# A whole decoder on one core: another order of TensorE's work in two attention stages

### Which function is being tuned?

```python
# L2_attn: 16 heads of 16, one shared key/value head, softmax inside blocks of 64 tokens
qb = q.reshape(B, H, n, ws, hd); kb = k.reshape(B, n, ws, hd); vb = v.reshape(B, n, ws, hd)
attn = softmax(einsum('bhnwd,bnud->bhnwu', qb, kb) * SCALE)
out = einsum('bhnwu,bnud->bhnwd', attn, vb)
...
# L3_xattn: 4 heads of 64, every token looks at the 1024 tokens and at 154 context rows (some masked)
attn = einsum('bhid,bhjd->bhij', qn, kn)          # j runs over 154 + 1024
attn = softmax(where(full_mask, attn, -max))
out = einsum('bhij,bhjd->bhid', attn, v)
```

### Which lines change?

In Perceiver attention the value products of groups 0 and 1 (and of 2 and 3), which are those of the two heads, become one run in which the heads alternate. Turns and scores are issued in another order: turns 0 and 1, the next unit's first scores, the products of groups 2 and 3 of the unit before, turns 2 and 3, the remaining scores, the product of group 4 of the unit before, turn 4, the products of groups 0 and 1. Groups 0, 1 and 2 are copied by VectorE and 3 and 4 by ScalarE (before: 0, 2, 4 and 1, 3), and VectorE inverts and stores after its maxima. In block attention the spreading product is issued right behind the scores and one tile later (t-4), and VectorE scales between the maximum and the subtraction of its iteration.

```diff
--- before.py
+++ after.py
@@ -1344,15 +1344,15 @@
                     for c in range(CH):
                         mm = pe.matmul(b_of(t)[:, ts(c, P)], spread[:, c, :], inv[:, t % 2, :], start=True, stop=True, skip_group_check=True)
                     mm.then_inc(spread_out, 1)
-                for t in range(TT + 3):
+                for t in range(TT + 4):
                     if t < TT:
                         scores(t)
+                    if t >= 4:
+                        spread_sums(t - 4)
                     if 1 <= t <= TT:
                         turn(t - 1)
                     if 2 <= t <= TT + 1:
                         products(t - 2)
-                    if t >= 3:
-                        spread_sums(t - 3)
 
             @block.scalar
             def _(act):
@@ -1376,6 +1376,11 @@
                     if t < TT:
                         dve.wait_ge(s_ready, 2 * F * (t + 1))
                         dve.tensor_reduce(top[:, t % 2], s_all, AX.X, ALU.max).then_inc(topped, 1)
+                    if t >= 4:
+                        dve.wait_ge(spread_out, t - 3)
+                        x = qT[:, :, ts(t - 4, P)]
+                        dve.tensor_tensor(x, b_of(t - 4).rearrange("p (c q) -> p c q", c=CH), x, ALU.mult).then_inc(stored, 1)
+                    if t < TT:
                         dve.wait_ge(topped, t + 1)
                         if t >= 2:
                             dve.wait_ge(turned, 2 * (t - 1))
@@ -1385,10 +1390,6 @@
                         if t >= 5:
                             dve.wait_ge(spread_out, t - 4)
                         dve.reciprocal(inv[:, (t - 3) % 2, :], r_of(t - 3)).then_inc(inverted, 1)
-                    if t >= 4:
-                        dve.wait_ge(spread_out, t - 3)
-                        x = qT[:, :, ts(t - 4, P)]
-                        dve.tensor_tensor(x, b_of(t - 4).rearrange("p (c q) -> p c q", c=CH), x, ALU.mult).then_inc(stored, 1)
 
 
 def block_window_attention(k):
@@ -2059,7 +2060,7 @@
     NU = TT * CH
     PARTS = 6
     G, SLOTS = 5, 6
-    by_act = (False, True, False, True, False)
+    by_act = (False, False, False, True, True)
     with k.sublayer(name) as (sb, sem):
         prob, ctx_prob, rests = sb("prob", [P, 2, 2, T]), sb("ctx_prob", [P, 2, 2, P]), sb("rests", [P, 2, 2, 32])
         probT = sb("probT", [P, SLOTS, 4, P])
@@ -2086,7 +2087,8 @@
             blocks = 4 if g < 4 else 3
             e.wait_ge(turned, m + 1)
             if m >= SLOTS:
-                e.wait_ge(pv_ready, m - SLOTS + 1)
+                old = m - SLOTS
+                e.wait_ge(pv_ready, old + 2 if old % G in (0, 2) else old + 1)
             return copy(probT[:, m % SLOTS, 0:blocks, :], k.ps[5 + m % 2][:, 0:blocks * P].rearrange("p (x q) -> p x q", x=blocks))
 
         with nc.Block() as block:
@@ -2121,19 +2123,24 @@
                         mm = pe.transpose(bank[0:64, ds(2 * P, P)], rests[:, n % 2].rearrange("p e n -> p (e n)"), k.ident[:])
                     mm.then_inc(turned, 1)
 
-                def multiply(n, g):
-                    t, c, m = n // CH, n % CH, n * G + g
-                    if c == 0 and g == 0 and t:
+                def multiply(n, b):
+
+                    t, c, m = n // CH, n % CH, n * G + 2 * b
+                    if c == 0 and b == 0 and t:
                         pe.wait_ge(stored, t)
                     wait_taken(pe, m)
-                    for x in range(4) if g < 4 else range(2):
-                        e = g % 2 if g < 4 else x
-                        j = g // 2 * 4 + x if g < 4 else TTB
-                        mm = pe.matmul(o_bank[64 * e:64 * e + 64, ts(c, P)], v[:, t // TTB, j, ds(c * P + 64 * e, 64)], probT[:, m % SLOTS, x, :],
-                                       start=g < 2 and x == 0, stop=False, tile_position=(0, 64 * e), skip_group_check=True)
-                    if g == 4:
-                        mm = pe.matmul(o_bank[:, ts(c, P)], vr[:, t // TTB, c, :], probT[0:64, m % SLOTS, 2, :], start=False, stop=True, skip_group_check=True)
-                    mm.then_inc(pv_ready, 1)
+                    if b < 2:
+                        wait_taken(pe, m + 1)
+                    for x in range(4 if b < 2 else 1):
+                        for e in range(2):
+                            slot, at, j = ((m + e) % SLOTS, x, 4 * b + x) if b < 2 else (m % SLOTS, e, TTB)
+                            mm = pe.matmul(o_bank[64 * e:64 * e + 64, ts(c, P)], v[:, t // TTB, j, ds(c * P + 64 * e, 64)], probT[:, slot, at, :],
+                                           start=b == 0 and x == 0, stop=False, tile_position=(0, 64 * e), skip_group_check=True)
+                            if b < 2 and x == 3:
+                                mm.then_inc(pv_ready, 1)
+                    if b == 2:
+                        pe.matmul(o_bank[:, ts(c, P)], vr[:, t // TTB, c, :], probT[0:64, m % SLOTS, 2, :], start=False, stop=True,
+                                  skip_group_check=True).then_inc(pv_ready, 1)
 
                 def turn_inv(t):
                     pe.wait_ge(inv_ready, t + 1)
@@ -2146,27 +2153,24 @@
                 for n in range(NU + 1):
                     if n < NU:
                         turn(n, 0)
-                    if n + 1 < NU:
-                        scores(n + 1, 0)
+                        turn(n, 1)
+                        if n + 1 < NU:
+                            scores(n + 1, 0)
                     if n:
-                        multiply(n - 1, 3)
+                        multiply(n - 1, 1)
                     if n < NU:
-                        turn(n, 1)
+                        turn(n, 2)
+                        turn(n, 3)
+                        if n + 1 < NU:
+                            scores(n + 1, 1)
+                            scores(n + 1, 2)
                     if n:
-                        multiply(n - 1, 4)
+                        multiply(n - 1, 2)
                         if n % CH == 0:
                             turn_inv(n // CH - 1)
                     if n < NU:
-                        turn(n, 2)
-                        if n + 1 < NU:
-                            scores(n + 1, 1)
+                        turn(n, 4)
                         multiply(n, 0)
-                        turn(n, 3)
-                        if n + 1 < NU:
-                            scores(n + 1, 2)
-                        multiply(n, 1)
-                        turn(n, 4)
-                        multiply(n, 2)
 
             @block.scalar
             def _(act):
@@ -2196,11 +2200,11 @@
                 exponentials(0)
                 for n in range(NU + 1):
                     if n < NU:
-                        take(act, act.copy, n, 1).then_inc(taken_a, 1)
+                        take(act, act.copy, n, 3).then_inc(taken_a, 1)
                     if n and n % CH == 0:
                         take_scale(n // CH - 1)
                     if n < NU:
-                        take(act, act.copy, n, 3).then_inc(taken_a, 1)
+                        take(act, act.copy, n, 4).then_inc(taken_a, 1)
                     if n + 1 < NU:
                         exponentials(n + 1)
 
@@ -2239,20 +2243,19 @@
                     maxima(0, b)
                 for n in range(NU + 1):
                     if n < NU:
-                        if n % CH == CH - 1:
-                            invert(n // CH)
                         take(dve, dve.tensor_copy, n, 0).then_inc(taken_v, 1)
+                        take(dve, dve.tensor_copy, n, 1).then_inc(taken_v, 1)
                     if n + 1 < NU:
                         maxima(n + 1, 0)
-                    if n and n % CH == 0:
-                        store(n // CH - 1)
                     if n < NU:
                         take(dve, dve.tensor_copy, n, 2).then_inc(taken_v, 1)
                     if n + 1 < NU:
                         maxima(n + 1, 1)
                         maxima(n + 1, 2)
-                    if n < NU:
-                        take(dve, dve.tensor_copy, n, 4).then_inc(taken_v, 1)
+                    if n < NU and n % CH == CH - 1:
+                        invert(n // CH)
+                    if n and n % CH == 0:
+                        store(n // CH - 1)
 
 
 def perceiver_attention(k):
```

### Where does the old version spend its time?

How to read it: one execution, slowest core, us unless ns; L and a number is a source line. 1 busy time by engine, 2 the same in 40 slices (tenths; PEclk the granted TensorE clock), 3 DMA queues, 4 the chain that set the end, 5 groups by cost and what they waited for, 6 DMA issues and landing times. The chain is left out here.

```text
span 6090.6 us, 63799 instructions
## 1 busy us (share of the span) xinstructions
PE 3566.7 (59%) x20010; PEld 2310.4 (38%) x20012; DVE 3148.8 (52%) x10041; ACT 1166.3 (19%) x3167; POOL 595.7 (10%) x372
## 2 busy tenths in 40 slices
PE   3640110110113884996778868356799495768997
PEld 1220000000001454885477835134445262444665
DVE  1219999999995472113255648655300103744452
ACT  1100000000001350221200028422111010322441
POOL 0001211211210002002042200000000202000000
PEclk7875555555556796998866669567698696889998
DMA  1020101101100003443000000000000232000000
GB/s 59 32 77 17 33 17 33 33 18 32 33 18 20 11 2 155 172 177 117 0 7 7 0 12 3 17 6 5 2 35 0 80 109 44 2 13 1 1 1 29
DMA packets 233710, 217.78 MB, mean 36 GB/s; under 512 B 179144, under 2 KB 213530, under 8 KB 228955
## 3 DMA queue, kind: packets, MB, share of 16 engines
q1 hardware_dynamic: 219226, 114.86, 6.8%
q0 software_dynamic: 14208, 99.63, 4.6%
HBM read 171.45 MB, written 42.99 MB: 35 GB/s over the span
## 5 line engine op out<-in xcount | busy, mean ns | idle before, releaser
L3499 PE MATMUL psum<-L0s_read,L0s_pick 128*32 128x512 f32 x256 | 148.1, 744 | 1337.0 <-POOL L0s_read L3477 1337.0
L3499 PEld LDWEIGHTS psum<-L0s_read,L0s_pick 128*32 128x32 f32 x256 | 32.5, 133 | 1452.5 <-issue 1452.5
L3531 DVE TENSOR_TENSOR L0s_t<-L0s_hist,L0s_jin 128x64 f32<-128x64 f32 x1024 | 314.3, 307 | 90.1 <-POOL L0s_add L3468 27.5
L3532 DVE TENSOR_TENSOR L0s_t<-L0s_hist,L0s_jin 128x64 f32<-128x64 f32 x1024 | 318.0, 311 | 0.0
L3511 ACT ACTIVATE L0s_out<-psum 32x512 f32<-32x512 f32 x32 | 18.8, 586 | 1507.7 <-PE psum L3499 1507.7
L2609 PE MATMUL psum<-L0f_xc,L0f_w 128*128 128x256 f32 x1344 | 300.6, 382 | 8.7 <-DMA L0f_w<-in_L_ffn_experts,L0f_experts 8.7
L3538 DVE TENSOR_TENSOR L0s_t<-L0s_jin,L0s_ts 128x64 f32<-128x64 f32 x1024 | 293.8, 287 | 0.0
L3540 DVE TENSOR_TENSOR L0s_hist<-L0s_t 128x64 f32<-128x64 f32 x1024 | 256.9, 251 | 35.2
L3536 DVE TENSOR_TENSOR L0s_t<-L0s_t,L0s_add 128x64 f32<-128x64 f32 x1024 | 274.4, 268 | 0.0
L2609 PEld LDWEIGHTS psum<-L0f_xc,L0f_w 128*128 128x128 f32 x1344 | 255.4, 192 | 43.3 <-issue 9.0
L2651 DVE TENSOR_TENSOR L0f_inner_h<-psum,L0f_gated 128x256 f32<-128x256 f32 x168 | 71.3, 424 | 365.9 <-ACT L0f_gated L2629 365.8
(11 more groups left out here) (813 smaller groups left out, 7697.5 us busy)
## 6 DMA issues: line engine op xcount, KB each, us to landing
L2f_w<-in_L_ffn_eW POOLq DMA_DIRECT2D x16, 1024.0 KB, 8.6
L0s_jin<-L0a_rows_decay SPq DMA_DIRECT2D x64, 128.0 KB, 2.9
L0s_jin<-L0a_rows_akn SPq DMA_DIRECT2D x64, 128.0 KB, 3.2
L0s_jin<-L0a_rows_kn SPq DMA_DIRECT2D x64, 128.0 KB, 3.4
L0s_jin<-L0a_rows_v SPq DMA_DIRECT2D x64, 128.0 KB, 3.3
L0f_slot_rows<-L0f_slots_zero SPq DMA_DIRECT2D x6, 1024.0 KB, 8.7
L0f_x<-L0f_slot_rows SPq DMA_DIRECT2D x24, 256.0 KB, 9.4
L0f_out_rows<-L0f_y SPq DMA_DIRECT2D x24, 256.0 KB, 9.6
```

The lines of the kernel that those rows point to most:

```text
L3499: mm = pe.matmul(k.ps[half][:BH, :], pick[:], read[:, ts(half, HALF), c, :], start=c == 0, stop=c == KD - 1)
L3531: dve.tensor_tensor(t_a[:], prev, row(1), ALU.mult).then_inc(step, 1)
L3532: dve.tensor_tensor(t_b[:], prev, row(0), ALU.mult).then_inc(step, 1)
```

### How fast was the old version?

| | before |
|---|---|
| median of 3 runs | 6098.27 us |
| the profiled execution, its own time | 6092.37 us |
| span of the profile | 6090.6 us |
| mean granted TensorE clock | 0.748 of full |
| PE busy | 3566.7 us (59%) |
| VectorE (DVE) busy | 3148.8 us (52%) |
| ScalarE (ACT) busy | 1166.3 us (19%) |
| GpSimd (POOL) busy | 595.7 us (10%) |
| block attention, first to last exponential | about 4100 to 4203 us of the span |
| Perceiver attention, first to last value product | 5573.2 to 5913.4 us of the span |

### What happened to the run time?

Run time went down by 1.6%.

The changed kernel takes 5996.69 us (median of 4 runs, 5992.27 to 5998.81) against 6096.91 us before: ratio 0.9836, 95% interval 0.9819 to 0.9853. That is 100 us less. The profiled execution took 5992.27 us.

The account below looks back on a forecast made before the run. Perceiver attention was taken as bound by TensorE, block attention by a chain between two engines (TensorE and VectorE). The sum was 6098 - 38 (Perceiver) - 25 (block) = 6035 us, range 6003 to 6064 us.

Parts of the forecast that it names:

- alternating products of the two heads overlap: Perceiver attention: both heads' value products share a step where they alternate; eight take 1.1 instead of about 2.1 us.
- What is lost again to new waits in Perceiver attention: Perceiver attention: new waits on ScalarE and for the store take back 0.8 us a unit, 26 us.
- the wait for the store: Perceiver attention: a wait in every second unit, counted within the 0.8 us a unit taken back.
- the chain over ScalarE: Perceiver attention: turn 4, copy, first exponential and three hand-overs make 1.7 us, against 1.0 us of TensorE products.
- The 64 us for the overlap: Perceiver attention: 1.0 us saved twice a unit, 64 us over 32 units if TensorE stays the bound.
- block attention is one closed chain: Block attention: bound by a chain between two engines; TensorE waits 3.03 us for the scaling, VectorE 4.61 us for scores.
- The length of an iteration after the change: Block attention: about 5.3 us a tile at the mixed clock, against near 7.8 us; 25 us gained.
- The other side of the forecast, 6105 us: Products do not overlap in the long run: Perceiver attention loses about 32 us, block attention gains 25; no separate chance.

### Why the prediction fell short

The prediction was 6035 us, from 38 us less in Perceiver attention and 25 us less in block attention. The kernel took 5996.7 us instead of 6096.9 us, outside the range; the direction and both places were right, and two terms of the sum were too small. The main cause of the measured outcome is twofold. In Perceiver attention, bound by TensorE, two runs of four value products, one for each head, became one run of eight that takes as long as four did (1.09 us); the stage went from 357.4 to 301.8 us. In block attention, bound by a chain through TensorE and VectorE, the scaling and the spreading product left that chain, and the granted clock rose with it; the stage went from 123.5 to 77.7 us.

**That alternating products of the two heads overlap: right, with a cause that was too narrow.** The prediction read from one pair of products, 0.44 us against 1.09 us for four of one head, that a pair costs one step, and took eight alternating products for 1.1 us. They take 1.09 us. But it put the whole gain down to the alternation. With the runs joined and nothing else changed in order, each still one head after the other, the stage fell from 357.4 to 319.5 us: 38 us from joining. Alternating within that run brought 12 us more, and the new order of turns and scores the last 6. That last split depends on the order: alternating took 23 us off TensorE's busy time, of which 11 came back as waits in the old order, while in the new order it brought 22.6 us of time (324.4 to 301.8).

A joined run of one head after the other took 1.58 us, for its second half starts while the first is still in the array (6 records in a tenth of a microsecond at that place, 3 elsewhere; 6 to 8 throughout when they alternate). The Trainium skill, "TensorEngine Tiling (Array Packing)", section "Tiling Modes", says that different tiles can load weights and multiply in parallel, and that a change of the tiling mode drains the engine. With the first point the trace agrees. An estimate of the two shares comes from the starts of the records. Within a run of one head they are 0.11 us apart, and from the last one to the next turn it is 0.20 us. From its start to the start of what follows, one run of four products takes 1.02 us and a joined run of eight, one head after the other, 1.51 us, which is 0.52 us less than two. The second half starts 0.49 us after the first, 0.43 us before it would have come in line, and the other 0.09 us are the change to turns that no longer comes there. Over 64 joints that is about 28 us of overlap and 6 us of changes; the last 4 of the 38 us are not accounted for.

**What is lost again to new waits in Perceiver attention: a term that was mis-sized, in both of its parts.** The prediction took back 0.8 us a unit, 26 us in all: 0.7 us because the copy of the last of the five groups of turns (turn 4) now stands on ScalarE ahead of the next unit's exponentials, and so 0.1 us for the wait for the store, in which VectorE scales a finished tile out of the bank that the next tile's products reuse. From mark to mark TensorE's idle time rose only from 5.5 to 18.7 us, by 13.2 us. The trace has 15 waits of 0.22 us behind the exponential, 3.4 us, and 15 of 0.66 us for the store, 9.9 us. They take turns from unit to unit, as after a wait for the store the exponential is ready in time. So the step that failed is the chain over ScalarE: 1.7 us were set against 1.0 us of products, and the difference was charged in every unit. If each of the three hand-overs is 0.15 us, then with the copy (0.58 us) and the exponential (0.69 us) they make 1.72 us even without turn 4, which was named with them. In a unit of the changed kernel turn 4 ends at 5687.67 us, the copy starts at 5687.71, the exponential at 5688.09 and the next turns at 5688.93: 1.26 us, most of it under products that take 1.09 us. The copy is of three blocks and takes 0.48 us, where the row used for it was of four, and the exponential starts 0.10 us before the copy's record ends. The wait for the store went the other way: 0.1 us a unit, or 0.2 us for each tile of two units, had been left for it, and it is 0.66 us.

**The 64 us for the overlap: nearly right.** TensorE's busy time in the stage fell by 68.8 us, 351.9 to 283.1 us: by 61.0 us with joined, alternating runs alone, and by 7.9 us more with the new order of turns and scores, which the prediction had not priced. With 13.2 us of added waits this gives the 55.6 us of the stage, where 38 us were predicted.

**That block attention is one closed chain: right.** Before, the products waited 3.03 us for the scaling, and VectorE 4.61 us for the next scores. With the spreading product moved alone, the stage took 106.2 us; with the scaling moved alone, 93.3 us; with both, 77.7 us. Neither half carries the whole gain: with the first the products still wait 2.20 us behind maximum, subtraction and reciprocal, and with the second the spreading product and the scores behind it wait 0.81 us for the reciprocal.

**The length of an iteration after the change: the term that was mis-sized most.** The prediction set 5.3 us a tile, TensorE's own work at the clock that the trace of the kernel before had, 0.75 in the stage (there it was busy for 5.0 us in each of ten steady tiles). But the clock was itself a result of the waits. In the changed kernel it is 1.00 in the steady tiles and the maxima follow each other in 3.96 us on the mean (43.5 us for 11 tiles), where it was 7.62 us: 3.66 us less a tile, where the prediction had 2.5. TensorE's own work is then 3.4 us a tile, and VectorE, busy for 3.5 us, is the fuller engine. A run of the old order, in which only products that nobody reads were put into TensorE's wait, parts the two effects: its clock was 1.00, its iterations took 6.43 us, and the stage shortened by 14.0 us. So of the 45.8 us the clock alone, in the old order, is worth 14 us, and the order, at the full clock, 32 us. The Trainium skill, "TensorE: Matmul & The Clock Gate", section "What's actually happening", describes the throttled state as the default that activity releases; by that rule the trace agrees, as the idle products alone took the clock from 0.75 to 1.00.

**The other side of the forecast, 6105 us, did not come near.** It needed products that do not overlap in a long run; even with the heads in a row they do so in part, and that kernel took 6014.8 us. (Its waits were set at 32 us, where the main sum had 26 us for the same ones; no reason was given, and 13.2 us were measured.)

### What carries over to other kernels?

When an engine waits for another in each iteration, size the iteration after the change by the slowest engine at the full clock as well as at the clock of the trace: if the change removes the waits, the low clock may go with them. When matmuls use only a part of the array's columns, put those of different parts side by side in one long run; joining the runs brought 38 us here, and alternating within them 12 us in one order of the rest and 23 us in another, as waits on other engines took back a part. When a chain is set against the work that hides it, write down both sides with the same start, so that no instruction is counted on one side alone, and charge the difference only where no other wait already covers it (here in every second unit).

### What did the runs show of the hardware that was not expected?

- More matmuls made the kernel faster: ten more records in each of 13 iterations, whose results nobody reads, took 11 us off the time (ratio 0.9981, interval 0.9971 to 0.9991), because the granted clock went from 0.75 to 1.00 and scores, products and spreading product shrank with it (0.65 us instead of 1.08 us for the value products).
- TensorE's busy share did not foretell its mean clock. In the steady tiles it was busy for 50.0 of 76.3 us (66%) before, and the clock was 0.75; with the spreading product moved alone, for 44.8 of 70.6 us (63%), at 0.85; with the scaling moved alone, for 39.5 of 58.2 us (68%), at 0.97. The waits before the value products were 3.03, 2.20 and 0.96 us in the iterations shown. The iterations themselves also became shorter with the same work in them (7.6, 6.4 and 5.3 us), and no run parts the two.
- Two half-width runs one after the other overlap where they meet: sixteen records in a row of heads took 1.58 us, against 1.09 us for each of the two runs of eight when turns lay between them.
